# Low-rank factors split once on 64 rows and loaded with repeated rows; spills issued ahead of stores in the last layer

## The diff under test

B is no longer repeated on the host: four batches of 16 rows are loaded for each of the two layers onto 64 partitions, one ScalarE copy and one VectorE subtraction per layer split them (at tiles 8 and 9 of layer 0), GpSimd writes high and low parts to memory, and SyncE reloads them to 128 partitions, each source row read four times, for layer 1 too. Layer 1's low-rank products wait for that reload. In the last layer of the first group GpSimd issues the spills of units 11 to 13 ahead of the stores and reloads of the result tiles of two quarters.

```diff
@@ -30,7 +30,7 @@
-LORA_B_FROM = (3, 11)
+LORA_B_AT = {3: 8, 1: 9}
@@ -178,7 +177,7 @@
-        kept_b = nc.dram_tensor("kept_b", [P, QUAD * D], F32, kind="Internal").ap()
+        kept_b = [nc.dram_tensor(f"kept_b{n}", [2, QUAD * RANK, D], F32, kind="Internal").ap() for n in range(2)]
@@ -230,7 +229,6 @@
         lora_b_loaded = sem("lora_b_loaded")
-        lora_b_top = sem("lora_b_top")
@@ -275,6 +273,11 @@
+        def factors(ap, layer, at):
+            n = 2 * at + (0 if layer == 3 else 1)
+            return ap[0:QUAD * RANK, n * D:(n + 1) * D]
@@ -331,22 +334,29 @@
-            def load_lora_b(g, layer, table):
-                rows = rows_of(g, 1 + layer // 2, table.shape[0])
+            def load_lora_b(g):
+                if g:
+                    sp.wait_ge(lora_added, 4 * HT * 2 * g)
+                for layer, table in ((3, lb3), (1, lb1)):
+                    rows = rows_of(g, 1 + layer // 2, table.shape[0])
+                    for b in range(QUAD):
+                        sp.dma_start(factors(lora_b_raw, layer, 0)[b * RANK:(b + 1) * RANK, :],
+                                     pick(table, rows[b])).then_inc(lora_b_loaded, 16)
+            def reload_lora_b(g, layer, b):
...
-                    sp.wait_ge(lora_b_kept, 16 * QUAD * (g + 1))
-                elif g:
-                    sp.wait_ge(lora_added, 4 * HT * 2 * g)
-                for b in range(QUAD):
-                    sp.dma_start(lora_b_raw[:, b * D:(b + 1) * D], pick(table, rows[b])).then_inc(lora_b_loaded, 16)
-            def reload_lora_b(g, b):
-                sp.wait_ge(lora_added, 4 * HT * (2 * g + 1))
-                sp.dma_start(lora_b[:, b * D:(b + 1) * D].bitcast(F32), kept_b[:, b * D:(b + 1) * D]).then_inc(
-                    lora_b_ready, 16)
+                    sp.wait_ge(lora_b_kept, 2 * 2 * 16 * (g + 1))
+                else:
+                    sp.wait_ge(lora_added, 4 * HT * (2 * g + 1))
+                for h in range(2):
+                    rows = lora_b[h * P // 2:(h + 1) * P // 2, b * D:(b + 1) * D].bitcast(F32)
+                    src = kept_b[layer // 2][h, b * RANK:(b + 1) * RANK, :]
+                    sp.dma_start(rows, src.unsqueeze(0).broadcast_to([P // 2 // RANK, RANK, D])).then_inc(
+                        lora_b_ready, 16)
@@ -403,11 +413,12 @@
                     if i == RAW + 2:
-                        load_lora_b(g, 3, lb3)
+                        load_lora_b(g)
...
                         load_lora_a(g, 1, a1)
-                    if i == OWN // 2 + OT:
-                        load_lora_b(g, 1, lb1)
+                    if i == OWN - 2:
+                        for b in range(QUAD):
+                            reload_lora_b(g, 1, b)
@@ -419,7 +430,7 @@
                     if i % HT == 0 and OT <= i < OT + QUAD * HT:
-                        reload_lora_b(g, (i - OT) // HT)
+                        reload_lora_b(g, 3, (i - OT) // HT)
@@ -470,15 +481,12 @@
-            def keep_lora_b(g, b):
-                n = 2 * QUAD * g + b + 1
-                pool.wait_ge(lora_b_top, n)
-                pool.wait_ge(lora_b_lo, n)
-                if g:
-                    pool.wait_ge(lora_b_ready, 16 * QUAD * g)
-                pool.dma_start(kept_b[:, b * D:(b + 1) * D], lora_b[:, b * D:(b + 1) * D].bitcast(F32)).then_inc(
-                    lora_b_kept, 16)
+            def keep_lora_b(g):
+                for n, layer in enumerate((3, 1)):
+                    pool.wait_ge(lora_b_lo, 2 * g + n + 1)
+                    for h in range(2):
+                        pool.dma_start(kept_b[layer // 2][h, :, :], factors(lora_b, layer, 1 - h).bitcast(F32)).then_inc(
+                            lora_b_kept, 16)
@@ -513,8 +521,7 @@
             pool.dma_start(kept_diag, aux_slot(0)).then_inc(diag_kept, 16)
-            for b in range(QUAD):
-                keep_lora_b(0, b)
+            keep_lora_b(0)
@@ -522,24 +529,25 @@
             masked_weights(0, AUX)
-            after = {AT["S1", 0]: (1, 1), AT["S4", 1]: (2, 2), AT["A22", 1]: (1, 2)}
...
                 spill(3, i)
-                if i in after:
+                if i == AT["S1", 0]:
                     for n in range(HT):
-                        store(0, after[i], n)
-                if i in (AT["S2", 1], AT["A22", 1]):
-                    c = after[AT["S1", 0] if i == AT["S2", 1] else AT["S4", 1]]
+                        store(0, (1, 1), n)
+                if i == AT["S2", 1]:
                     for n in range(HT):
-                        reload(0, c, n)
-            for n in range(HT):
-                reload(0, (1, 2), n)
+                        reload(0, (1, 1), n)
+            for c in FINISHED[1:3]:
+                for n in range(HT):
+                    store(0, c, n)
+            for c in FINISHED[1:3]:
+                for n in range(HT):
+                    reload(0, c, n)
...
                 reload(0, (2, 1), n)
-            for b in range(QUAD):
-                keep_lora_b(1, b)
+            keep_lora_b(1)
@@ -652,21 +660,13 @@
-            def lora_b_part(g, layer, b):
-                n = 2 * QUAD * g + (QUAD if layer == 1 else 0) + b
-                cols = slice(b * D, (b + 1) * D)
-                act_e.wait_ge(lora_b_loaded, 16 * (n - b + QUAD))
-                if n:
-                    act_e.wait_ge(lora_b_lo, n)
-                copy(lora_h[P // 2:P, :], lora_b_raw[P // 2:P, cols], LORA_SCALE[layer]).then_inc(lora_b_hi, 1)
-                copy(lora_b[0:P // 2, cols], lora_b_raw[0:P // 2, cols], LORA_SCALE[layer]).then_inc(lora_b_top, 1)
+            def lora_b_part(g, layer):
+                act_e.wait_ge(lora_b_loaded, 2 * QUAD * 16 * (g + 1))
+                copy(factors(lora_b, layer, 1), factors(lora_b_raw, layer, 0), LORA_SCALE[layer]).then_inc(lora_b_hi, 1)
...
                 act_e.wait_ge(h_summed, n + 1)
-                act_e.wait_ge(lora_b_lo, 2 * QUAD * (g + 1))
@@ -695,9 +695,9 @@
                     if layer == 0:
-                        for l, first in zip((3, 1), LORA_B_FROM):
-                            if first <= t < first + QUAD:
-                                lora_b_part(g, l, t - first)
+                        for l in (3, 1):
+                            if t == LORA_B_AT[l]:
+                                lora_b_part(g, l)
@@ -967,13 +967,11 @@
-            def lora_b_part(g, layer, b):
-                n = 2 * QUAD * g + (QUAD if layer == 1 else 0) + b
-                cols = slice(b * D, (b + 1) * D)
-                dve.wait_ge(lora_b_hi, n + 1)
+            def lora_b_part(g, layer):
+                dve.wait_ge(lora_b_hi, 2 * g + (1 if layer == 3 else 2))
                 nc.vector.scalar_tensor_tensor(
-                    lora_b[P // 2:P, cols], lora_b_raw[P // 2:P, cols], LORA_SCALE[layer],
-                    lora_h[P // 2:P, :].bitcast(F32), ALU.mult, ALU.subtract).then_inc(lora_b_lo, 1)
+                    factors(lora_b, layer, 0), factors(lora_b_raw, layer, 0), LORA_SCALE[layer],
+                    factors(lora_b, layer, 1).bitcast(F32), ALU.mult, ALU.subtract).then_inc(lora_b_lo, 1)
@@ -1258,11 +1256,7 @@
                         pe.wait_ge(h_ready, 2 * n + 2)
-                        if layer == 1:
-                            pe.wait_ge(lora_b_top, 2 * QUAD * (g + 1))
-                            pe.wait_ge(lora_b_lo, 2 * QUAD * (g + 1))
-                        else:
-                            pe.wait_ge(lora_b_ready, 16 * QUAD * (g + 1))
+                        pe.wait_ge(lora_b_ready, 2 * 16 * QUAD * (n + 1))
@@ -1345,8 +1339,8 @@
         "a3": a3.reshape(-1, RANK, KT, P).transpose(0, 3, 2, 1).reshape(-1, P, KT * RANK),
-        "lb1": np.tile(np.asarray(L1_cond_lora_Bs), (1, P // RANK, 1)),
-        "lb3": np.tile(np.asarray(L3_cond_lora_B_w).transpose(0, 2, 1), (1, P // RANK, 1)),
+        "lb1": np.asarray(L1_cond_lora_Bs),
+        "lb3": np.asarray(L3_cond_lora_B_w).transpose(0, 2, 1),
```

## The program it belongs to

```python
x = x + einsum('bsi,boi->bso', x, W0[ids0])
x = x + einsum('bti,oi->bto', x, W1) + b1 + 2.0 * einsum('btr,bro->bto', einsum('bti,bir->btr', x, A1[ids1]), B1[ids1])
x = x + einsum('bsi,oi->bso', x, W2) + b2 + coeff[:, None, None] * einsum('bsi,bio->bso', x, 2 * mask - 1)
x = x + einsum('bsd,od->bso', x, W3) + b3 + einsum('bsr,bor->bso', einsum('bsd,brd->bsr', x, A3[ids3]), B3[ids3])
```

## Baseline

| what | value |
|---|---|
| median of three runs | 738.73 us |
| profiled execution, its own time | 738.67 us |
| its span | 736.9 us |
| TensorE matmul busy | 721.7 us (98%), 4800 instructions |
| VectorE busy | 532.6 us (72%), 591 instructions |
| ScalarE busy | 433.2 us (59%), 539 instructions |
| GpSimd busy | 102.0 us (14%) |
| granted TensorE clock, mean | 1.0 |
| DMA traffic | 200.12 MB, mean 272 GB/s |

### One profiled run, no edit

One profiled execution on the slowest core, in us unless ns is written; L12 is line 12 of the kernel. 1 busy time (PEld: TensorE's weight loads), 2 busy tenths in 40 slices (PEclk: granted clock), 3 DMA queues, 4 the chain that ended last, 5 costly groups with the idle time before them and its releaser, 6 DMA issues.

```text
span 736.9 us, 12144 instructions
## 1 busy us (share of the span) xinstructions
PE 721.7 (98%) x4800; PEld 666.0 (90%) x4800; DVE 532.6 (72%) x591; ACT 433.2 (59%) x539; POOL 102.0 (14%) x195
## 2 busy tenths in 40 slices
PE   4999999999999999999999999999999999999998
PEld 4999998888999999888899999888889999988886
DVE  5798789957898997993747968482289699748022
ACT  6486667455598986645326957433358699643210
POOL 5000011131021111140530200000001112001010
PEclk9999999999999999999999999999999999999999
DMA  8997788498489879779999996725547888764532
GB/s 304 403 344 247 289 290 341 142 366 307 160 288 368 295 239 356 264 282 404 379 384 397 304 359 197 268 102 207 196 132 258 312 306 283 261 225 167 190 136 107
DMA packets 61067, 200.12 MB, mean 272 GB/s; under 512 B 7746, under 2 KB 14402, under 8 KB 61010
## 3 DMA queue, kind: packets, MB, share of 16 engines
q1 hardware_dynamic: 43090, 134.24, 51.5%
q0 software_dynamic: 17344, 64.58, 23.8%
q10 hardware_dynamic: 576, 0.52, 0.2%
HBM read 156.84 MB, written 42.47 MB: 270 GB/s over the span
## 4 chain that ended last, share of the span: by engine, by line
PE 91%; DVE 4%; DMA 3%; SPq 1%; ACT 0%; issue 0%
PE bank L1154 28%; PE bank L1155 28%; PE bank L1156 28%; PE bank L1220 4%; DMA w_lo_f<-w_dram 2%; PE bank L1227 2%; DVE w_lo L823 2%; DMA w_lo_f<-mask_dram 1%; DVE lora_b L974 1%; DVE act L891 0%; DVE act L903 0%; DVE val L885 0%; SPq L308 0%; SPq L343 0%; ACT w_hi L554 0%
## 5 line engine op out<-in xcount | busy, mean ns | idle before, releaser
L1154 PE MATMUL bank<-act,w_hi 128*128 128x256 f32 (+1 forms) x1472 | 466.3, 317 | 12.0 <-DVE w_lo L1131 10.5
L1155 PE MATMUL bank<-act,w_hi 128*128 128x256 f32 (+1 forms) x1472 | 465.8, 316 | 0.0
L1156 PE MATMUL bank<-act,w_lo 128*128 128x256 f32 (+1 forms) x1472 | 465.3, 316 | 0.0
L1154 PEld LDWEIGHTS bank<-act,w_hi 128*128 128x128 f32 x1472 | 282.0, 192 | 28.8 <-DVE w_lo L1131 10.5
L1156 PEld LDWEIGHTS bank<-act,w_lo 128*128 128x128 f32 x1472 | 281.9, 191 | 17.8
L1155 PEld LDWEIGHTS bank<-act,w_hi 128*128 128x128 f32 x1472 | 282.1, 192 | 16.0
L823 DVE TENSOR_TENSOR w_lo<-w_lo_f,w_hi 128x1024 fp32r<-128x1024 f32 x147 | 179.0, 1219 | 56.4 <-ACT w_hi L554 56.3
L554 ACT ACTIVATE w_hi<-w_lo_f 128x1024 fp32r<-128x1024 f32 (+1 forms) x149 | 155.2, 1044 | 72.8 <-PE bank L1156 21.2
L551 ACT ACTIVATE val<-bank,bias 128x512 f32<-128x512 f32 x96 | 64.1, 681 | 89.8 <-PE bank L1156 89.7
L870 DVE SCALAR_TENSOR_TENSOR w_lo_f<-w_lo_f,coeff_sb,aux 128x1024 f32<-128x1024 f32 x64 | 81.8, 1278 | 29.7 <-ACT w_lo_f L583 28.0
L554 ACT ACTIVATE act<-val 128x512 fp32r<-128x512 f32 (+1 forms) x120 | 71.3, 600 | 51.6 <-DVE val L962 25.0
(11 more groups left out here) (44 smaller groups left out, 307.1 us busy)
## 6 DMA issues: line engine op xcount, KB each, us to landing
w_lo_f<-w_dram SPq DMA_DIRECT2D x91, 512.0 KB, 6.5
w_lo_f<-mask_dram SPq DMA_DIRECT2D x64, 512.0 KB, 4.3
kept_hi<-w_hi POOLq DMA_DIRECT2D x28, 512.0 KB, 6.3
kept_lo<-w_lo POOLq DMA_DIRECT2D x28, 512.0 KB, 7.7
aux<-w_dram POOLq DMA_DIRECT2D x32, 448.0 KB, 4.8
w_lo<-kept_lo SPq DMA_DIRECT2D x28, 512.0 KB, 3.5
w_hi<-kept_hi SPq DMA_DIRECT2D x28, 512.0 KB, 4.4
lora_b_f<-lb_dram SPq DMA_DIRECT2D x16, 512.0 KB, 7.3
```

Source lines behind the costliest of these rows:

```text
L1154: nc.tensor.matmul(dst, lhs_hi, moving_hi, start=start, stop=False, skip_group_check=more)
L1155: nc.tensor.matmul(dst, lhs_hi, moving_lo, start=False, stop=False, skip_group_check=more)
L1156: return nc.tensor.matmul(dst, lhs_lo, moving_hi, start=False, stop=stop, skip_group_check=more)
```

## On the chip

Run time went up by 10.3%.

The changed kernel takes 814.66 us, the median of four runs (811.1 to 818.98), against 738.87 us before; the ratio is 1.1028, with a 95% interval of 1.1006 to 1.105. The forecast was 737.7 us. The profiled execution took 818.98 us, its span is 817.2 us, 80.3 us over that of before.

What follows compares the result with a forecast made beforehand. The prediction took TensorE to bound the kernel; 738.7 us less the 1.0 us wait for the second half's activations gave 737.7 us, with 736.9 to 738.8 us eight times in ten.

Steps and rivals of the forecast that it cites:

- TensorE bounds the kernel: Whole kernel: TensorE waits 10.5 us before its first matmul, untouched by the change, then 1.0 and 0.5 us on VectorE.
- no stalls hide in it: Starts of the four shared layers' low-rank products: first two periods agree within 0.01 us, the third is 0.7 us longer.
- 12 VectorE operations, 28 ScalarE copies and 5 MB less: Whole kernel: 12 of 16 VectorE operations, 28 of 32 ScalarE copies and about 5 of 200 MB traffic go.
- the wait of 1.0 us near 62 us: First layer: TensorE's wait for the second half's activations should vanish with fewer factor bytes and later splits, gaining 1.0 us.
- spills ahead of stores: At 350 to 385 us: they free weight slots earlier, but TensorE doesn't wait there, so worth nothing.
- the reloads repeat the rows: Traffic of B: it arrives on 16 rows per batch, is split on 64, and reloads repeat rows; about 5 MB saved.
- keep the same reloaded bytes: Masked layers: their reloaded bytes stay the same, so the 0.5 us wait is unlikely to go.
- strongest way to slower: SyncE's queue: a late second-group spill would stall layer 1's reloads and weight loads behind, TensorE some 3 us; 741 us.

## Review

### Why the prediction was wrong

The main cause of the measured outcome, 1.10 times the time before, is the shape of the new reloads. Each reads `[4 repeats, 16 rows, 1024]` of memory and writes 64 partitions. Such a copy, issued from SyncE, runs on four of the 16 DMA engines (the DMA share is 0.26 while these reloads run almost alone), and the weight loads behind the first set of eight land 18 to 24 us after their issue; with the reloads on all engines such loads took 6 to 10. TensorE then waits, and works on at half the clock for a while. Shown: with the reloads cut into copies of 16 rows, the same repeated reads, the kernel took 745.4 us instead of 814.7; with nothing but a leading dimension of four in the source of the reloads of the kernel before (and its spills cut in four to match), it took 775.6 instead of 739.1 us; with sources of four and of two separate blocks over rows that differ, the stall of a masked layer (layer 2) was 17.8 and 37.8 us against none with one block.

The number of engines stands in the traces. Where only reloads are under way, the DMA share is 1.05 at 252 GB/s with a source of 64 rows in a row, 0.26 at 96 GB/s with four blocks of 16 and 0.13 at 51 GB/s with two blocks of 32; the changed kernel's own reloads have 0.26 at 100 GB/s. The Trainium skill, DMA: Bandwidth & Descriptors, section Why a DMA increments its semaphore by 16 and not by 1, says that the slowest dimension (not of size 1) of both patterns decides: the copy gets the largest number up to 16 that divides both, four here. The traces agree, with 0.26 for four and 0.13 for two. The same page, section Rules for kernel authors, warns of "a leading zero-stride broadcast of c copies" by name, and the trace of the changed kernel agrees, with its share of 0.26.

An estimate from this case's rows: at 100 GB/s the eight reloads of 2.1 MB take 21 us. The weight load behind the first eight landed 33.8 us after the first of them was issued, 13 us more than that, so the estimate covers most of the delay but not all. Between 100 and 110 us, with the weight loads under way as well, all engines were busy (share 0.96) at only 237 GB/s; the kernel before moved 402 GB/s at a share of 1.03. Why the engines are slower then was not found.

Point by point:

- The prediction said that TensorE bounds the kernel and that no stalls hide in it. That was right, and with GpSimd's order alone, the low-rank products still start 179.6 to 179.7 us apart.
- It counted 12 VectorE operations, 28 ScalarE copies and 5 MB less. Right: 12 and 28 instructions and 5.2 MB less in the page after.
- It said that the wait of 1.0 us near 62 us would vanish, and took this for its whole gain. The wait did vanish, but a wait of 0.9 us stood at 30 us (1.6 us in the kernel with 16-row copies). The change need not be its cause: two kernels that load and split the factors as before had both the wait of 1.0 us and one of 1.2 us before 40 us. The first low-rank products started at 117.15 us with 16-row copies, at 117.26 and 117.27 us in those two kernels and at 117.52 us before, so no gain of 1.0 us can be seen.
- It said that spills ahead of stores are worth nothing. Alone the new order gave 738.0 against 739.1 us, 0.14%; nearly right.
- The step that failed is "the reloads repeat the rows". The forecast counted the reloads by their bytes alone (the masked layers "keep the same reloaded bytes") and put no term for them into its sum, in either layer; it gave no reason why they should run as fast as the copies of 128 rows that they replace. The shape in the diff, a broadcast put in front, was not priced. That term measured 80.3 us of span over four sets of eight reloads: 17.9, 24.0, 19.6 and 18.8 us.
- Its strongest way to slower, at 741 us, named the right queue, reloads ahead of weight loads in SyncE's, but tied the danger to a late spill. In the changed kernel SyncE had no wait for the spill; the slow course of the reloads themselves held up the loads behind them.
- Where the 80.3 us of span went: 63.5 us are waits of TensorE, 16.8 us are longer busy time for the same matmuls, in stretches with the granted clock down to 0.50.

Left open: with the reloads cut into 16 rows the kernel is still 0.8% slower than before (1.0049 to 1.0107). Four times as many issues on SyncE, 3.6 to 5.0 us for each eight, are the likely reason; that all DMA engines were busy at only 214 GB/s meanwhile is another, and the two were not told apart. With reloads that are both few and spread over all engines (64 rows in a row, written to memory four times) the kernel took 775.8 us, but there SyncE waited 24.6 us for the added spills; whether the change gains anything without such spills was not tried.

### What to carry to other kernels

Price a copy by the leading dimension of both of its patterns before pricing its bytes: a broadcast or a gap that puts a small number in front confined it to that many engines here (four and two of 16), and the copies behind it in the queue paid. Fewer bytes and fewer instructions on engines that are not the bound brought nothing that could be measured here; slow copies in the queue that feeds the bound cost 18 to 24 us for each set of eight. A missing landing time in the issue table, a DMA share of 0.26 or 0.13 while loads are due, and sequencer issues that grow from 0.5 to 3 us were its marks in these profiles.

### What the runs showed of the hardware that was not expected

- The reloads keep the DMA engines busy at little more than half the rate when they run on all of them. At 83 to 100 us of the kernel with 16-row copies the DMA share is 1.03 at 214 GB/s, where the kernel before reached 407 GB/s at that share:

```profile
83.00:100.00 17.00, 17.00 (x144) 17.00 (x143) 8.22 (x10) 6.50 (x8) 0.00 (x0) 1.00 1.03 214
```

  It is not the small size of the copies alone: reloads of 256 KB from 64 rows in a row had a share of 1.05 at 252 GB/s, some 16 GB/s for each engine, where four engines by themselves moved 100 GB/s, 25 GB/s each. What these copies have in common, 64 rows or fewer to write or the memory they read, was not told apart.

- Sixteen spills of 256 KB from GpSimd, whose destination has a leading dimension of four, were issued from 66.4 to 77.0 us, and the last landed at 100.1 us, 23.7 us after its own issue. From the first issue that is about 125 GB/s (4.2 MB in 33.7 us), with weight loads running beside them. In the kernel before with a leading dimension of four, spills of 32 rows, 128 KB each, landed in 4.2 us. Shape and number were not told apart for these.
- A stall costs more than its length. In TensorE's wait of 16.64 us that ended at 119.4 us of the changed kernel the granted clock fell to 0.50, and over the whole kernel TensorE's matmuls took 16.8 us more.
